# The second feed-forward weight by seven products of half blocks, in two passes over the contraction

### Which function is being tuned?

```python
x = x + attn(_layernorm(x), ...)              # not touched here
h = _layernorm(x)
up_gate = jnp.einsum('bsd,hd->bsh', h, W1)    # (4, 2048, 8192)
up_lin = jnp.einsum('bsd,hd->bsh', h, W3)
hidden = jax.nn.silu(up_gate) * up_lin
hidden = fwht(hidden)                         # Walsh-Hadamard over 8192, / sqrt(8192)
out = x + jnp.einsum('bsh,dh->bsd', hidden, W2)   # W2: (2048, 8192), the product that is changed
```

### Which lines change?

The second product is cut into 16 rounds of two output chunks and half of the contraction each: rounds 0 to 7 take the first two weight units of all eight pairs of output chunks, rounds 8 to 15 the last two. A round's result is added to a row in SBUF that is loaded before the round and stored after it: rounds 0 to 7 store to the residual in device memory, rounds 8 to 15 load that again and store to the output. Rounds 0, 1, 2 and 8 are plain, of 128 matmuls. The other twelve form 2 x 2 blocks of (output chunk, token half) x (even, odd contraction part) and do seven products of 16 matmuls, 112 in all. For these VectorE makes eight weight sums a round (`sums_13`, `sums_2`, `sums_4`), 32 sums of activations, 16 for each pass (`turned_form`), and six half-row adds a round in place of two full ones; ScalarE copies one accumulator and two partial results a round. The four folds a round stay. Rows are moved as halves of 512 tokens, in a different order, and a weight slot is freed by a later product than before.

```diff
+NROUND = 16
+PLAIN = (0, 1, 2, 8)
+TURNED = [n for n in range(NROUND) if n not in PLAIN]
+LASTA = TURNED.index(7)
+ROW_ADDS = [2 if n in PLAIN else 6 for n in range(NROUND)]
+
+
+def row_base(n):
+    return sum(ROW_ADDS[:n])
+
+
+def row_done(n, k):
+    return row_base(n) + (k // 2 + 1 if n in PLAIN else {0: 3, 3: 4, 2: 5, 1: 6}[k])
+
+
+def row_order(n):
+    return (0, 1, 2, 3) if n in PLAIN else (0, 3, 2, 1)
+
+
+def unit_of(j):
+    n = j // 4
+    return 2 * (n % 8) + j % 4 // 2, 2 * (n // 8) + j % 2
...
+        def hview(g, u, s):
+            t = [lnx, xhid[:, 0:16 * NTOK], xhid[:, 16 * NTOK:32 * NTOK], att][g]
+            return t[:, 4 * u * NTOK:4 * (u + 1) * NTOK].rearrange("p (i s t) -> p i s t", s=2, t=SUB)[:, :, s, :]
+
+        def tview(m, ph, g, v):
+            if m == 4:
+                return hview(g, 2 * ph + v, 1)
+            if ph and m != 5:
+                return hview(g if m == 7 else 2 + g, v, 0)
+            if m == 7:
+                t = lnx[:, 8 * NTOK + (2 * g + v) * 4 * SUB:8 * NTOK + (2 * g + v + 1) * 4 * SUB]
+            else:
+                n = [2, 4][g] if (m, ph) == (5, 0) else [0, 6][g]
+                t = xcv[:, (n + v) * 2048:(n + v + 1) * 2048]
+            return t.rearrange("p (i t) -> p i t", t=SUB)
+
+        def rhs_view(m, ph, g, v):
+            if m < 4:
+                return hview(g if m == 1 else 2 + g, 2 * ph + v, 1 if m == 3 else 0)
+            return tview(m, ph, g, v)
+
+        DS1 = [rab[:, n * NTOK:(n + 1) * NTOK] for n in range(2)]
+        DS24 = [sv[:, :], sk[:, :]]
+        ROW = [half(rb, 0), half(rb, 1), half(sc, 0), half(sc, 1)]
+        PART = rd[:, :]
+
+        def dbanks(n):
+            return {m: 4 * (n % 2) + i for i, m in enumerate("xvy")}
...
-            src = d_w2[j // 4][:, (j % 4) * 2048:(j % 4 + 1) * 2048]
-            L2[j] = add_load("e", [0, 1, 6, 7][j - 4], src, ("w2p", j + 1)) if 4 <= j < 8 else \
-                ring_load(src, "w2p", j + 1)
+            n = j // 4
+            d, u = unit_of(j)
+            src = d_w2[d][:, u * 2048:(u + 1) * 2048]
+            if n in PLAIN:
+                freed = ("w2p", j + 1 if n < 8 else 12 + j - 32 + 1)
+            elif j % 4 < 2:
+                freed = ("dw", 7 * TURNED.index(n) + 4, "ds", 8 * TURNED.index(n) + 7 + j % 2)
+            else:
+                freed = ("dw", 7 * TURNED.index(n) + 6)
+            if 4 <= j < 8:
+                L2[j] = add_load("e", [0, 1, 6, 7][j - 4], src, freed)
+            elif n > 8 and j % 4 >= 2:
+                L2[j] = add_load("e", (2 if n % 2 else 4) + j % 2, src, freed)
+            else:
+                L2[j] = ring_load(src, *freed)
...
+            def down(n, k, g, b, s, first, last):
+                d, u = unit_of(4 * n + k)
+                return E.matmul(bank(4 * (n % 2) + 2 * (k // 2) + s),
+                                wbuf(L2[4 * n + k])[:, g * 512 + b * 128: g * 512 + (b + 1) * 128],
+                                half(hid_dn(16 * g + 4 * u + b), s), start=first, stop=last, skip_group_check=True)
+
+            def unit(n, k, groups, first=False, last=False):
+                E.wait_ge(S["w2t"], 4 * n + k + 1)
                 for g in groups:
-                    for i in range(4):
+                    for b in range(4):
                         for s in range(2):
-                            down(d, s, 16 * g + 4 * u + i, first and g == groups[0] and i == 0, False)
+                            mm = down(n, k, g, b, s, first and g == groups[0] and b == 0,
+                                      last and g == groups[-1] and b == 3)
+                return mm
+
+            def plain_round(n):
+                if n == 8:
+                    E.wait_ge(S["hr2"], 16)
+                for k in range(4):
+                    if n > 1 and k % 2 == 0:
+                        E.wait_ge(S["xadd"], row_done(n - 2, 1 + k) if n == 2 else row_base(n - 1))
+                    unit(n, k, (0, 1, 2, 3), k % 2 == 0, k % 2 == 1).then_inc(S["w2p"], 1)
+
+            def turned_round(n):
+                w, ph = TURNED.index(n), n // 8
+                A = [wbuf(L2[4 * n + v]) for v in range(2)]
+                Bw = [wbuf(L2[4 * n + 2 + v]) for v in range(2)]
+                out = {1: "x", 7: "v", 6: "y", 2: "x", 5: "y", 4: "v", 3: "y"}
+                for m in WPROD:
+                    if m == 1:
+                        E.wait_ge(S["xadd"], row_base(n - 1))
+                        E.wait_ge(S["w2t"], 4 * n + 2)
+                    elif m == 7:
+                        E.wait_ge(S["ds"], 8 * w + 4)
+                        E.wait_ge(S["dt"], 24 if ph else 4)
+                    elif m == 6:
+                        E.wait_ge(S["ds"], 8 * w + 6)
+                        E.wait_ge(S["dc"], 3 * w + 1)
+                        E.wait_ge(S["dt"], 28 if ph else 12)
+                    elif m == 5:
+                        E.wait_ge(S["dc"], 3 * w + 2)
+                    elif m == 4:
+                        E.wait_ge(S["w2t"], 4 * n + 4)
+                        E.wait_ge(S["xadd"], row_base(n) + 1)
+                        E.wait_ge(S["dt"], 32 if ph else 16)
+                    elif m == 3:
+                        E.wait_ge(S["ds"], 8 * w + 8)
+                        E.wait_ge(S["dc"], 3 * w + 3)
+                    for v in range(2):
+                        lhs = {1: A[v][:, 0:1024], 2: A[v][:, 1024:2048], 3: DS24[v], 4: Bw[v][:, 1024:2048],
+                               5: DS1[v], 6: DS24[v], 7: Bw[v][:, 0:1024]}[m]
+                        for g in range(2):
+                            rhs = rhs_view(m, ph, g, v)
+                            for b in range(4):
+                                mm = E.matmul(bank(dbanks(n)[out[m]]), lhs[:, (4 * g + b) * 128:(4 * g + b + 1) * 128],
+                                              rhs[:, b, :], start=(m in (1, 7) and v + g + b == 0),
+                                              stop=(v == 1 and g == 1 and b == 3), skip_group_check=True)
+                    mm.then_inc(S["dw"], 1)
...
-            for u in range(4):
-                unit(0, u, (1, 2), u == 0)
-                if u == 0:
-                    pair_hadamard(NPAIR - 1)
-            unit(1, 0, (1, 2), True)
-            unit(1, 1, (1, 2))
-            for u in range(4):
-                E.wait_ge(S[f"hr{u}"], 16)
-                unit(0, u, (0,))
-            unit(1, 2, (1, 2, 0))
-            unit(1, 0, (0,))
-            unit(1, 1, (0,))
-            unit(1, 3, (1, 2, 0))
+            unit(0, 0, (1, 2), True)
+            pair_hadamard(NPAIR - 1)
+            unit(0, 1, (1, 2))
+            unit(0, 2, (1, 2), True)
+            unit(0, 3, (1, 2))
+            for v in range(2):
+                E.wait_ge(S[f"hr{v}"], 16)
+                unit(0, v, (0,))
+                unit(0, 2 + v, (0,))
+            E.wait_ge(S["fhc"], NOP)
+            for k in range(4):
+                unit(1, k, (1, 2, 0), k % 2 == 0)
             for b in range(4):
                 E.wait_ge(S["bfv"], len(BF_LIST) + 1 + b + 1)
-                for d in range(2):
-                    for u in range(4):
+                for n in range(2):
+                    for k in range(4):
                         for s in range(2):
-                            mm = down(d, s, 48 + 4 * u + b, False, b == 3 and u == 3)
+                            mm = down(n, k, 3, b, s, False, b == 3 and k % 2 == 1)
                         if b == 3:
                             mm.then_inc(S["w2p"], 1)
-            for d in range(2, NCH - 1):
-                if d >= 4:
-                    E.wait_ge(S["xadd"], d - 3)
-                for u in range(4):
-                    E.wait_ge(S["w2t"], 4 * d + u + 1)
-                    for g in range(4):
-                        for i in range(4):
-                            for s in range(2):
-                                mm = down(d, s, 16 * g + 4 * u + i, g + u + i == 0, g + u + i == 9)
-                    mm.then_inc(S["w2p"], 1)
-            d = NCH - 1
-            E.wait_ge(S["xadd"], d - 3)
-            for s in range(2):
-                for u in range(4):
-                    E.wait_ge(S["w2t"], 4 * d + u + 1)
-                    for g in range(4):
-                        for i in range(4):
-                            mm = down(d, s, 16 * g + 4 * u + i, g + u + i == 0, g + u + i == 9)
-                mm.then_inc(S["w2p"], 1)
+            for n in range(2, NROUND):
+                if n in PLAIN:
+                    plain_round(n)
+                else:
+                    turned_round(n)
...
-            for j in range(8, 64):
+            def row_add(n, k, part, src, before):
+                if before:
+                    E.wait_ge(S["xadd"], before)
+                else:
+                    E.wait_ge(S[f"xr{k}"], 16 * (n + 1))
+                E.tensor_tensor(ROW[k], ROW[k], src, ALU.add).then_inc(S["xadd"], 1)
+
+            def plain_rows(n):
+                for e in range(2):
```

(222 more changed lines are left out.)

### What did one profiled run look like?

One profiled execution on the slowest core, in us unless ns is written; L12 is line 12 of the kernel. 1 busy time (PEld: TensorE's weight loads), 2 busy tenths in 40 slices (PEclk: granted clock), 3 DMA queues, 4 the chain that ended last, 5 costly groups with the idle time before them and its releaser, 6 DMA issues.

```text
span 2122.1 us, 28891 instructions; the slowest of 8 cores (2118.6 to 2122.1 us)
## 1 busy us (share of the span) xinstructions
PE 2091.5 (99%) x9638; PEld 942.3 (44%) x9638; DVE 1234.2 (58%) x1627; ACT 744.9 (35%) x1172; POOL 180.2 (8%) x345
## 2 busy tenths in 40 slices
PE   7999999999999999999999999999999999999999
PEld 2444444444444444444444444444444444444444
DVE  4768878776666137653566566555665775444342
ACT  3455448655555565421333333333333200000000
POOL 2000000000000100111000000000000000000000
PEclk9999999999999999999999999999999999999999
DMA  9944444434344974788954754444444756555552
GB/s 152 227 68 73 80 70 74 73 66 86 70 90 94 233 122 74 124 136 143 209 109 82 164 93 80 86 86 88 80 80 88 164 109 138 118 110 111 117 119 60
DMA packets 65871, 230.56 MB, mean 109 GB/s; under 512 B 6464, under 2 KB 6592, under 8 KB 64704
## 3 DMA queue, kind: packets, MB, share of 16 engines
q0 software_dynamic: 49104, 178.28, 48.9%
q1 hardware_dynamic: 16624, 50.44, 7.5%
HBM read 385.98 MB, written 20.97 MB: 192 GB/s over the span
## 4 chain that ended last, share of the span: by engine, by line
PE 89%; DVE 4%; issue 3%; ACT 2%; DMA 1%; DVEq 0%; POOL 0%; ACTq 0%; POOLq 0%
PE ps L797 31%; PE ps L396 28%; PE ps L813 21%; PE ps L580 5%; PE ps L746 1%; DVE rca L892 1%; DMA att<-xdup 1%; DMA wring<-wv 1%; PE ps L670 0%; DVE xcv L895 0%; PE ps L440 0%; ACT rd L1573 0%; ACT rd L1571 0%; DVE x_sb L1125 0%; PE ps L667 0%
## 5 line engine op out<-in xcount | busy, mean ns | idle before, releaser
L797 PE MATMUL ps<-xcv,wring 128*128 128x512 bf16 x1296 | 306.2, 379 | 0.0
L396 PE MATMUL ps<-xcv,wring 128*128 128x512 bf16 x1152 | 254.0, 379 | 0.7 <-DVE xcv L895 0.5
L396 PE MATMUL ps<-att,wring 128*128 128x512 bf16 x1024 | 228.7, 379 | 0.0
L813 PE MATMUL ps<-x_sb,wring 128*128 128x512 bf16 x960 | 217.3, 379 | 0.0
L1803 POOL DMA_DIRECT2D wring<-w x208 | 109.7, 530 | 1137.2 <-PE ps L797 609.2
L797 PE MATMUL ps<-lnx 128*128 128x512 bf16 x864 | 204.1, 379 | 0.0
L797 PEld LDWEIGHTS ps<-xcv,wring 128*128 128x128 bf16 x1296 | 126.8, 98 | 152.9
L396 PEld LDWEIGHTS ps<-xcv,wring 128*128 128x128 bf16 x1152 | 112.0, 98 | 136.5 <-issue 2.2
L396 PE MATMUL ps<-lnx,wring 128*128 128x512 bf16 x768 | 171.0, 379 | 0.0
L1289 DVE TENSOR_TENSOR rca<-wring 128x1024 bf16<-128x1024 bf16 x60 | 41.5, 692 | 197.7 <-DMA wring<-w 196.8
L396 PEld LDWEIGHTS ps<-att,wring 128*128 128x128 bf16 x1024 | 100.2, 98 | 120.8
(11 more groups left out here) (243 smaller groups left out, 2673.1 us busy)
## 6 DMA issues: line engine op xcount, KB each, us to landing
wring<-w POOLq DMA_DIRECT2D x208, 512.0 KB, 6.3
x_sb<-x SPq DMA_DIRECT2D x4, 4096.0 KB, 30.7
wring<-wk POOLq DMA_DIRECT2D x28, 512.0 KB, 6.3
wring<-wv POOLq DMA_DIRECT2D x28, 512.0 KB, 6.4
wring<-wq POOLq DMA_DIRECT2D x16, 512.0 KB, 6.2
wring<-wg POOLq DMA_DIRECT2D x16, 512.0 KB, 7.2
wring<-wo POOLq DMA_DIRECT2D x16, 512.0 KB, 11.3
res<-x_sb SPq DMA_DIRECT2D x8, 1024.0 KB, 31.0
```

The lines of the kernel that those rows point to most:

```text
L396: mm = E.matmul(bank(bk), wv[:, c * 128:(c + 1) * 128], rhs(c), start=(c == 0), stop=(c == NCH - 1), skip_group_check=True)
L797: mm = E.matmul(bank(QB[v][out[m]]), lhs[m][:, c * 128:(c + 1) * 128], RHS[m][:, c * SUB:(c + 1) * SUB], start=(m in (1, 7) and c == 0), s ...
L813: return E.matmul(bank(2 * (d % 4) + s), wbuf(L2[4 * d + u])[:, g * 512 + i * 128: g * 512 + (i + 1) * 128], half(hid_dn(c), s), start=fir ...
```

### How long did it take before?

| | |
|---|---|
| median of 3 runs | 2124.51 us (2123.87 to 2506.66) |
| profiled execution | 2123.62 us, span 2122.1 us |
| spans of the eight cores | 2118.6 to 2122.1 us |
| granted TensorE clock | 0.999 on every core |
| TensorE busy | 2091.5 us (99%) |
| VectorE busy | 1234.2 us (58%) |
| ScalarE busy | 744.9 us (35%) |
| GpSimd busy | 180.2 us (8%) |
| HBM read, written | 385.98 MB, 20.97 MB |

### What was expected?

TensorE was taken to bound the stage, busy at full granted clock in all but its last stretch. 2124.5 us less 41.3 us of saved matmuls plus 19 us of waits gave 2102 us, with 8 in 10 between 2088 and 2120 us.

### Faster or slower?

New time over old: 1.0144, so slower.

The changed kernel takes 2155.78 us (median), the kernel before 2124.51 us; the ratio is 1.0144, with a 95% interval of 1.012 to 1.0168. It is slower, by 1.4%, where 2102 us, a gain of 1%, was forecast. Some executions of most kernels are disturbed and far longer; they are left out of all ratios, though they have moved the medians a little (the undisturbed ones of the changed kernel took 2153.24 to 2156.34 us).

The account below looks back on a forecast made before the run.

Parts of the forecast that it names:

- The saving: Second product: 16 of 128 matmuls leave each of twelve rounds, 192 of 0.215 us, at most 41.3 us.
- doubled row traffic: Rows, 1 MB in and 1 MB out per round: DMA share from about 0.6 to perhaps 0.8, mean not moved far.
- The 20.7 us of work: VectorE in a 24.1 us seven-product round: 16 fold operations, 8 sums, six half-row adds at 0.69 us, 86% busy.
- The waits that were forecast, 19 us: Time given back as TensorE waits on VectorE in the second product, 19 us in all.
- the crowded start: Rounds 0 to 2: butterflies, folds, 16 activation sums and plain row adds crowd VectorE, already at 74%; 8 us.
- second pairs of weight units that land late: Rounds 3 to 6: slots free at 13.8 us, load lands 5.3 us later; about 1.7 us a round, some 7 us.
- all later rounds: Second set of 16 activation sums over rounds 7 and 8 about 3 us; last seven rounds 1 us.
- The strongest way to a loss: Heavier transfers delay weights; VectorE falls 5 to 7 us behind in each of twelve rounds; about 2165 us at worst.

### Why was the prediction wrong?

The forecast was 2102 us (2088 to 2120), a gain of 1%; measured were 2155.78 us, a loss of 1.4%, a ratio of 1.0144 (1.012 to 1.0168) to the kernel before.

**The main cause.** Each half row of the output now goes back to device memory after every round, and the same SBUF buffer is loaded again for the next. The store and the load run beside 2 MB of weight loads a round, and where round 0 hands its buffers over to round 1 they took 7.5 to 12.9 us (medians; the loads of the last two half rows, after the rush, 3.9 us). VectorE works in order and stood before these rows, with the next rounds' weight folds and sums behind it: 23.2 us for those of round 1, for which TensorE then waited 20.6 us. Later it stood before rows another 39.3 us in eight waits, but 25.1 us of them came in the last third of the stage, where they cost TensorE 4.7 us at most. With the stores and reloads between rounds alone left out, and VectorE's work unchanged, the kernel took 2105 to 2111 us, and the second product 429.5 us instead of 477.8 us (446.2 us before the change). That is 48.3 us less, more than the 41.3 us that the seven products save. TensorE's waits fell from 60.7 to 21.7 us by it.

**The saving was right.** 192 matmuls of 0.215 us, 41.3 us, are gone from the stage. The account closes with it: 446.2 - 41.3 + 60.7 us of waits gives 465.6 us, and of the 12.1 us to the measured 477.8 us about 10 us (an estimate, worked out in the last section) are the granted clock, which was below full after the longer waits (0.84 in one stretch of 100 us).

**The step that failed: "doubled row traffic raises the DMA share from about 0.6 to perhaps 0.8 without moving the mean far".** The share was forecast well (0.72 to 0.75 in full stretches). But a mean share says nothing of a chain of transfers, and the forecast had no term for one: the sum puts the store, wait and reload between two rounds at nothing. The median of 4.4 us for a row store before would have let it pass. But there two rows take turns in two buffers, a reloaded one is needed some 50 us later, and VectorE waited for none. Now rounds 0 and 1, which end within a few microseconds of each other, take the same buffers. What a store costs at that very place stood in the trace before:

```profile
1731.81 0.34 SPq L1851 DMA_DIRECT2D out<-rb  x1
1742.61 0.32 SPq L1854 DMA_DIRECT2D rb<-res  x1
```

The first row store is issued at 1731.81 us, just after four weight loads, and the reload that waits for its end at 1742.61 us: 10.8 us for a store whose median is 4.4 us.

With only a quarter of the bytes of each weight load the kernel took 2116.26 us, a ratio of 0.9948 (0.9934 to 0.9963) to the kernel before. The row transfers took 3.2 to 4.5 us at that handover and VectorE's wait for the rows of round 1 fell from 23.2 to 7.2 us: it is the company of the weight loads that made the trips long. The Trainium skill says in "DMA: Bandwidth & Descriptors", section Issuing engines are not separate DMA queues, that transfers issued from different engines run on the same 16 DMA engines and interleave. The traces agree: with SyncE's rows and GpSimd's weights on different queues, shrinking the weights shortened the store of a half row from 12.9 to 4.2 us (`res<-sc`).

**The order of VectorE was seen as a risk only for its amount of work and for late weights.** The 20.7 us of work forecast for a 24.1 us round of seven products rests on 0.69 us an operation, and that was right. Halving every fold, 5.5 us less a round, brought 2133.65 us, 22 us less than the changed kernel, by shortening TensorE's waits on weight sums from 22.5 to 7.2 us. But it left the wait before round 2 at 19.6 us and those for half rows at 11.1 us. For these a busy engine was not the trouble; an engine in order behind a late transfer was. Moving the row adds of rounds 1 and 2 behind work that needs no row took 2148.32 us: 20.6 us of wait went, 9.3 us came before round 3 for the rows of round 1, and 10.3 us within round 3 for its first half row, which round 2 now gave back later.

**The waits that were forecast, 19 us, were about right in sum.** Without the row trips there remain 21.7 us and a rest of 2.9 us. The forecast named 8 us for the crowded start, some 7 us for second pairs of weight units that land late, and 4 us for all later rounds; measured were 13.7 us in rounds 3 and 4, where VectorE is still catching up, 8.0 us in rounds 5 to 7, and nothing later. That the sums agree so well is in part luck: the start was put too low and the later rounds too high, and this run also lacks the row traffic. For each late pair 1.7 us had been put; it was 2.3 to 3.0 us in rounds 5 to 7, and 0.4 us when only a quarter of each weight unit was loaded as well, so the mechanism was the one named and the size was low: weight loads landed after 7.6 us there (median) rather than 5.3 us, and after 11.5 us in the changed kernel itself.

**The strongest way to a loss** was named as heavier transfers that delay the weights, and VectorE with them by 5 to 7 us in each of twelve rounds. The heavier transfers were there, but what they held up was the rows, and most of it in two handovers out of plain rounds, 0 to 1 (20.6 us) and 8 to 9 (7.4 us). Twelve times 5 to 7 us is 60 to 84 us, more than the 41.3 us that the forecast then gives back; only its 2165 us goes with the larger figure. Its chance of 0.05 for over 2% was not refuted by 1.4%; the range, which ended at 2120 us, left such a loss out.

### What carries over to other kernels?

Splitting a contraction into passes that keep partial rows in device memory, with all row buffers used in every round, turns a store and reload with time to spare into a chain of store, wait and reload that the next round's first add waits for. Follow that one chain at the worst handover, with transfer times taken where the DMA engines are busiest, and look at what stands behind the wait in the order of the engine that adds, and of the engine that issues the transfers. Two ways out, neither of them run here, are to give the partial rows buffers of their own, or to put nothing urgent behind them. A saving on the bounding engine is worth what is left after such waits, so take the traffic out in one run: if that alone turns a loss into a gain, as here with 48.3 us, look for another plan for the rows before giving up the arithmetic.

### What did the runs show of the hardware?

The waits cost more than their length, since the granted clock falls in them. Windows of 5 us of the changed kernel around the longest wait:

```profile
1740.00:1745.00 5.00, 4.95 (x24) 2.28 (x24) 0.00 (x0) 0.00 (x0) 0.00 (x0) 1.00 1.04 212
...
1750.00:1755.00 5.00, 0.00 (x0) 0.00 (x0) 0.00 (x0) 0.00 (x0) 0.00 (x0) 0.50 1.02 212
...
1765.00:1770.00 5.00, 3.63 (x11) 1.43 (x12) 4.72 (x7) 0.00 (x0) 0.00 (x0) 0.58 0.63 204
1770.00:1775.00 5.00, 5.00 (x25) 2.24 (x23) 4.89 (x7) 0.00 (x0) 0.00 (x0) 1.00 0.18 56
```

TensorE stops at 1745.7 us; from 1750 us the granted clock is 0.50 of 2.4 GHz, which is 1.2 GHz, and after work is taken up again at 1766.4 us it is back at full in the window from 1770 us. While it is at 0.50, matmuls follow each other at 0.43 us instead of 0.215 us (their weight loads start at 1767.18, 1767.61 and 1768.03 us). In the whole stage TensorE worked for 20.5 us at that clock, which costs half of it, an estimate of 10 us of the rest of 12.1 us. The rest does not follow the sum of the waits: beside 21.7 us of waits it was 2.9 us without the row trips (3.5 us of work at the lower clock), and beside 22.1 us it was 9.6 us with a quarter of each weight load (17.5 us of such work). The Trainium skill describes in "TensorE: Matmul & The Clock Gate", section Part 1: The HAM clock gate, a half-rate state for an idle TensorE that activity releases; the 0.50 and the return to 1.00 in these windows agree.

The same 256 KB row store took 12.9 us or 4.2 us (median of `res<-sc` in 1728 to 1760 us), according to whether the weight loads that another queue had under way were of 512 or 128 KB.
